# One more TensorE product per group in the convolution edge stages of a four-layer graph network

**Trace summary.** How to read it: one execution, slowest core, us unless ns; L and a number is a source line. 1 busy time by engine, 2 the same in 40 slices (tenths; PEclk the granted TensorE clock), 3 DMA queues, 4 the chain that set the end, 5 groups by cost and what they waited for, 6 DMA issues and landing times. The chain is left out here.

```text
span 4395.8 us, 72815 instructions
## 1 busy us (share of the span) xinstructions
PE 3382.7 (77%) x13920; PEld 1659.6 (38%) x13920; DVE 3296.0 (75%) x8785; ACT 2472.2 (56%) x7452; POOL 3185.6 (72%) x3110
## 2 busy tenths in 40 slices
PE   0888887995999999999930088887997888886676
PEld 0333334662444434444410033332665333334554
DVE  1677767994888888888868746564999556658999
ACT  0333335995555555555537745554999444435777
POOL 1577777996788888888636667775787677766887
PEclk9898898997999999999965589998999899988998
DMA  9322226995455455555459923232998222226786
GB/s 382 116 75 76 74 77 211 318 317 136 117 128 130 120 132 121 128 129 120 115 168 371 355 73 82 81 82 75 317 326 281 73 78 78 77 69 205 240 241 201
DMA packets 582482, 713.96 MB, mean 162 GB/s; under 512 B 77680, under 2 KB 407734, under 8 KB 582130
## 3 DMA queue, kind: packets, MB, share of 16 engines
q1 hardware_dynamic: 491446, 533.50, 40.6%
q0 software_dynamic: 84672, 141.06, 12.0%
q10 hardware_dynamic: 6268, 38.40, 2.1%
HBM read 484.47 MB, written 244.35 MB: 166 GB/s over the span
## 5 line engine op out<-in xcount | busy, mean ns | idle before, releaser
L564 POOL DMA_INDIRECT aggregates<-agg_out,scatter_index x588 | 589.9, 1003 | 324.4 <-issue 183.0
L1329 ACT ACTIVATE y_chunk<-residual,ln_minus_mean_rstd,ln_rstd 128x160 f32<-128x160 f32 x1568 | 700.9, 548 | 76.0 <-DMA x_layer<-y_chunk 55.5
L1398 POOL TENSOR_TENSOR ln_rstd<-ln_var_eps,minus_half 128x4 f32<-128x4 f32 x392 | 497.5, 1269 | 108.6 <-ACT ln_var_eps L1338 73.1
L552 POOL DMA_INDIRECT gathered<-x_layer,gather_index x392 | 394.2, 1006 | 132.0 <-issue 114.2
L1293 PE MATMUL psum<-self_weights,x_chunk_T 128*128 128x160 f32 (+1 forms) x2352 | 429.2, 328 | 58.1 <-ACT x_chunk_T L1352 54.3
L644 PE MATMUL psum<-identity,scaled_x 128*128 128x128 f32 x588 | 152.8, 296 | 384.4 <-ACT scaled_x L598 359.2
L1504 DVE BATCH_NORM_STATS2 ln_stats<-residual 128x6 f32<-128x160 f32 x1568 | 396.2, 309 | 6.8
L709 DVE COPY gather_index<-src_index 128x4 int32 (+1 forms) x147 | 25.4, 173 | 496.4 <-DMA gathered<-x_layer,gather_index 372.8
L1293 PEld LDWEIGHTS psum<-self_weights,x_chunk_T 128*128 128x128 f32 x2352 | 359.7, 197 | 94.1 <-ACT x_chunk_T L1352 53.4
L552 POOL DMA_INDIRECT gathered<-in_x,gather_index x196 | 212.8, 1086 | 153.1 <-ACT scaled_x L598 63.2
L880 POOL DMA_INDIRECT aggregates<-agg_out,last_index x196 | 234.5, 1196 | 114.5 <-issue 62.8
(11 more groups left out here) (231 smaller groups left out, 10449.4 us busy)
## 6 DMA issues: line engine op xcount, KB each, us to landing
x_layer<-y_chunk SPq DMA_DIRECT2D x294, 320.0 KB, 4.7
x_chunk<-x_layer SPq DMA_DIRECT2D x294, 320.0 KB, 4.6
agg_chunk<-aggregates SPq DMA_DIRECT2D x196, 320.0 KB, 5.4
sh_rows<-in_sh_big SPq DMA_DIRECT2D x49, 768.0 KB, 8.5
agg_chunk<-aggregates SPq DMA_DIRECT2D x98, 384.0 KB, 5.7
aggregates<-zero_rows ACTq DMA_DIRECT2D x1, 36864.0 KB
x_chunk<-in_x SPq DMA_DIRECT2D x98, 322.0 KB, 3.8
agg_chunk<-aggregates SPq DMA_DIRECT2D x98, 322.0 KB, 3.8
```

The lines of the kernel that those rows point to most:

```text
L552: eng.indirect_dma_start(gathered[:, par, b, 0:width], None, x_table[l][:, :], bass.IndirectOffsetOnAxis(idx_src[:, par, b:b + 1], 0))\
L564: eng.indirect_dma_start(agg_table[:, :], bass.IndirectOffsetOnAxis(idx_last[:, q, b:b + 1], 0), agg_out[:, q, b, :], None, bounds_check=N ...
L1329: op = eng.activation(y_out[:, buf, b, :], res[:, buf, b, :], ACT.Identity, bias=shift[:, buf, b:b + 1], scale=rstd[:, buf, b:b + 1])
L1398: eng.tensor_tensor(rstd[:, buf, :], var_eps[:, q, :], minus_half[:, 0:T], ALU.pow)\
```

**Timings so far.**

- median of 3 runs: 4392.32 us (4391.31 to 4588.6)
- the profiled execution: 4397.57 us, its span 4395.8 us
- TensorE (PE) busy: 3382.7 us, 77% of the span
- VectorE (DVE) busy: 3296.0 us, 75%
- GpSimd (POOL) busy: 3185.6 us, 72%
- ScalarE (ACT) busy: 2472.2 us, 56%
- chain that ended last: POOL 11%, issue 10%, DVE 10%, ACT 5%, PE 4%

**Computes.**

```python
# x0: 64 scalars, x1: 32 vectors of 3; a: node attribute
w  = silu(edge_scalars @ Wfc1) @ Wfc2              # edge weights, 192 columns
f0 = x0 @ Wl1_0 * a * inv8
f1 = einsum('num,uv->nvm', x1, Wl1_1) * a * inv32
e0, e1 = f0[edge_src], f1[edge_src]                # gather
mid0 = w0 * e0 * sh0
mid1 = w3 * einsum('eum,em->eu', e1, sh1) / sqrt(3)
mid2 = w1 * e0 * sh1
mid3 = w2 * e1 * sh0
n0..n3 = segment_sum(mid0..mid3, edge_dst) / cnt   # scatter
x = layernorm(x + sc + alpha * conv(n0..n3))
```

**Modification.** Behind the two edge products, whose end is announced by the second one, TensorE multiplies the hidden values by the weights of the second edge product once more (128x128 by 128x512, float32) into bank H. Nothing reads that result; the next group's hidden product overwrites it.

```diff
                     wait(eng, S["products"], g)
                     eng.matmul(bank(E1), W(l, "E1"), xt1[:, :], start=True, stop=True)
                     eng.matmul(bank(E2), W(l, "E2"), xt2[:, :], start=True, stop=True).then_inc(S["e_mm"], 1)
+                    eng.matmul(bank(H), W(l, "E2"), hid[:, :], start=True, stop=True)
                 if live(s, 2, NG):
                     g = s - 2
                     eng.wait_ge(S["scan_s"], at(S["scan_s"], g + 1))
```

**Effect.** New time over old: 0.9973, so close to no change.

The changed kernel takes 4380.18 us (median of 20 runs, 4356.78 to 4398.48) against 4389.81 us for the kernel before in as many runs: a ratio of 0.9973, 95% interval 0.9961 to 0.9985. That is a real gain, but a small one: 9.6 us between the medians, some 12 us by the ratio, where 98 us were forecast. One run of the kernel before, at 4588.6 us, was in a slower state and is left out of the ratio.

The account below looks back on a forecast made before the run. GpSimd's work was taken to bound layer 2, a low TensorE clock to cost layers 0 and 3 the rest. (1.04 + 0.96) us x 49 = 98 us off 4392 gives 4294 us; predicted 4296 us, range 4268 to 4350.

Parts of the forecast that it names:

- It stands in the 2.01 us wait and leaves about 1 us idle.: Layers 0 and 3: the 1.02 us extra product fills TensorE's wait for the vector scan, keeping the clock up in most groups.
- 1.04 x 49 = 51 us: Layer 0's edge stage: 1.04 us off each of 49 groups, from 11.47 us to layer 2's 10.43.
- Layers 0 and 3 then come to layer 2's pace.: Edge stages of layers 0 and 3: from 11.47 and 11.39 us a group to 10.43, together 98 us off.
- A fifth of 440 us at half speed, 44 us of work lost: about what those layers lack.: Layers 0 and 3: mean clock 0.90 loses 1.15 us in each of some 38 groups, about their lack against layer 2.
- Layer 2 was judged rightly: Layer 2's edge stage: GpSimd's own work sets the pace, 10.43 us a group, so it gains next to nothing.
- the product delaying the turning back: Layers 0 and 3: clock falls anyway, 98 x 1.02 = 100 us added, 4492 us; slower by over 2% given 0.02.

**Why the prediction was wrong.**

The forecast was 98 us less; the measured gain was about 12 us (ratio 0.9973). The mechanism was right in kind: idle time ahead of the turning back of the sums lets TensorE's clock fall, and a product that nobody reads can prevent it, at no cost in time that a run showed. With a second such product the kernel got faster still (4356.78 us), so the product's own 1.02 us did not eat the gain.

Three steps of the sum were wrong, and none explains the missing 86 us alone. The main cause, by what the runs took off, is the second: at full clock layers 0 and 3 don't come to layer 2's pace, because GpSimd's gathers wait for a VectorE scan. Taking that wait away, beside two products and with the clock at 0.99 to 1.00 either way, was worth 34 us (4356.78 to 4322.39 us; 31 us of it show in the three edge stages of the profiles). Next comes the first: the one product was too short for layer 0's waits, so that the clock there kept falling; a second product was worth some 25 us (the ratio to the kernel before went from 0.9973 to 0.9915). And some 26 us (0.53 us for 49 groups) were counted for layer 3 and were not there to gain.

**"It stands in the 2.01 us wait and leaves about 1 us idle."** That row came from layer 3 and was used for layer 0 as well. In layer 0 a wait of mostly 3.5 to 3.7 us came about every third or fourth group; with one product 2.60 to 2.84 us stayed idle, and the clock fell to half at every one of the ten such waits between 220 and 620 us. Layer 0 therefore kept its pace: 11.51 us a group before and after, at a clock of 0.90 and 0.92, and of its forecast 1.04 x 49 = 51 us some 6 came, outside that stretch (the stage from its third group on went from 584.6 to 578.9 us). The run that settles it put a second product behind the first and changed nothing else: one fall in place of ten, clock 1.00, 11.07 us a group. In layer 3, where the waits really were about 2 us, one product did what was forecast: falls from seven to two, clock from 0.93 to 0.99.

**"Layers 0 and 3 then come to layer 2's pace."** They do not, even at full clock. Layer 3 came to 10.70 us a group and layer 0, with two products, to 11.07; layer 2 runs at 10.47 to 10.51. The kernel before shows as much: from one group's first gather to the next one's, its median group took 11.1 us in layer 0 and 10.6 in layer 3, against 10.3 in layer 2. GpSimd's eight indirect DMAs set the pace once the clock is up (in layer 3 of the changed kernel they and the issue time between them make up 96% of the chain that ended last; in layer 0 with two products 92.7 of GpSimd's 94.6 us of idle time is issue). But in layers 0 and 3 one gather in most groups meets VectorE's scan of the vectors and waits for it: mean gather 1102 ns in layer 0 and 1036 ns in layer 3 before the change, 974 ns in layer 2. With the scan reading its message from PSUM instead of SBUF the gathers took 963 and 967 ns; with this and one product the two layers ran at 10.77 and 10.45 us a group and the kernel at 4341.8 us. With this and two products, 10.74 and 10.38 us, and 4322.39 us: 71 us under the kernel before in the same batch. The kernel that comes nearest to the forecast needed both obstacles gone, and TensorE had hardly any idle time left in it (357 of 360 us busy in layer 2, 385 of 400 in layer 0).

**"A fifth of 440 us at half speed, 44 us of work lost: about what those layers lack."** The two numbers agreed by chance. The stretch from which layer 3's pace was counted ran to 3960 us, into the last groups, where nothing is gathered: inside the stage the pace before was 10.90 us, not 11.39, so layer 3 lacked 0.43 us a group against layer 2, and not 0.96. (Layer 0's count stands: 11.51 inside against 11.47.) And time at half clock isn't paid in full. From one product to two in layer 0 the clock rose from 0.92 to 1.00, worth 0.08 x 400 = 32 us of TensorE work, and the pace fell by 0.44 us, 15 us for the 35 groups of that stretch. The 20 executions of the changed kernel say the same: 0.01 more of mean clock, 44 us of TensorE work over the span, goes with 22 us less time (a fitted line, correlation -0.78). In TensorE's timeline of the kernel before a slow group of 12.9 to 13.6 us in layer 3, from one turning back to the next, is usually followed by one of 9.6 to 9.8, where the others take 10.6: the pipeline makes a part of it good.

Layer 2 was judged rightly: 10.47 us a group before, 10.51 after. The forecast's way to the other side, the product delaying the turning back, showed in no run.

The Trainium skill, page "TensorE: Matmul & The Clock Gate", section "HAM oscillation — how this bites in real kernels", describes loops whose waits make the clock fall again on each pass. The trace agrees in kind: twelve falls in the 35 groups of layer 0's stretch before and ten after, so about every third pass and not each.

**What to carry to other kernels.**

Size a filler by the longest wait of each stage it stands in, not by one row of one stage: the same product stopped five of seven falls in layer 3 and two of twelve in layer 0. Before giving a faster engine credit for its whole lost time, find what limits the pace at full clock; the median group of this very stage (11.1 and 10.6 us here) is a better measure than a sister stage's pace (10.43). And take a pace only from a stretch that ends before the pipeline runs empty.

**What the runs showed of the hardware.**

A GpSimd indirect gather that starts while a VectorE scan with both inputs in SBUF is running ends no sooner than some 0.8 us after that scan. In layer 3 of the changed kernel a gather begun 0.11 us into a scan of 1.28 us took 1.97 us; gathers begun 0.77 us into it took 1.3 us; both ended 0.79 us after the scan's end. Every gather over 1.2 us in the three edge stages of the kernel before and of the changed one began inside such a scan. Gathers begun 0.07 to 0.09 us into one escaped (0.97 us, four of them in layer 0 of the changed kernel). In layer 2 most scans begin just behind a gather's start (0.13 us in one place) and that gather takes 1.00 us. The scan of the scalars, as long but reading one input from PSUM, stretched no gather, and once the vector scan read from PSUM, at the same 1.28 us, the mean gather fell to 963 to 967 ns in all three layers.

The Trainium skill, page "SBUF — State Buffer", section "SBUF: two separate sides", says that VectorE and GpSimd share a pair of SBUF ports, that a VectorE instruction with two SBUF inputs and a GpSimd one that reads SBUF exclude each other, and that the one that starts first has the pair for its whole length. For the gather behind a scan the traces agree, 1.97 us against 0.98, if a gather counts as a GpSimd instruction that reads SBUF, which the section doesn't say. The other direction isn't seen: a scan that began 0.13 us into a gather still took 1.28 us.
